# Matmuls without a reader in PE's idle time, constant rows shared between DMA and ACT, and a new order of the work

## The edit

- Before chosen steps of PE, ahead of the first `scores` and behind the last `pv`, it puts matmuls of a constant (256 columns each) into a PSUM bank that nothing reads then: 22 ahead of the first step, and elsewhere as many as fit into the idle time that the plan foresees.
- DMA copies the constant rows to tiles 1 to 4. For tiles 5, 6 and 7 ACT sets them, rows 64 to 127, in six operations; the load of q for these tiles waits for that.
- Durations and starting times in the plan's tables are new, and the choice of the next step may wait a little (`PATIENCE`) for a more pressing one.
- All bonuses are new, and so is the engine that normalises a chunk: in the first stage Pool, ACT, Pool, DVE, DVE in place of DVE, DVE, Pool, Pool, ACT; in the last one Pool, Pool, DVE, DVE, Pool in place of DVE, DVE, ACT, DVE, Pool.

```diff
-DMA_TIME = dict(save=0.9, load=0.64, max_rows=0.2, store=0.3, fill=1.8)
+DMA_TIME = dict(save=0.9, load=0.64, max_rows=0.2, store=0.3, fill=2.75)
...
-WEIGHTS_AT, WT_AT, TANH_AT, VALUES_AT = 4.3, 8.3, 4.3, 4.3
-X_AT = [3.3, 4.9, 7.5, 8.5, 9.5]
+WEIGHTS_AT, WT_AT, TANH_AT, VALUES_AT = 4.9, 8.4, 5.2, 4.9
+X_AT = [3.85, 6.5, 9.2, 10.0, 11.0]
+
+FILLERS_FIRST, FILLER_TIME, FILLER_LEAST, FILLER_MARGIN = 22, 0.11, 0.4, 0.2
+
+PATIENCE = {"DVE": 0.03, "ACT": 0.06, "Pool": 0, "PE": 0.06, "SP": 0.0}
...
-FIRST_NORMED_BY = ["DVE", "DVE", "Pool", "Pool", "ACT"]
-LAST_NORMED_BY = ["DVE", "DVE", "ACT", "DVE", "Pool"]
+FIRST_NORMED_BY = ["Pool", "ACT", "Pool", "DVE", "DVE"]
+LAST_NORMED_BY = ["Pool", "Pool", "DVE", "DVE", "Pool"]
...
-FILLS = [(1, 3), (4, 4)]
+FILLS = [(1, 3), (4, 1)]
+SET_BY_ACT = [5, 6, 7]
+SET_AT = 5.2
...
+    def idle_matmuls(self):
...
+        steps = [node for node in self.items if self.nodes[node]["engine"] == "PE"]
+        first = next(k for k, (name, _) in enumerate(steps) if name == "scores")
+        last = max(k for k, (name, _) in enumerate(steps) if name == "pv")
+        counts, end = {}, 0.0
+        for k, node in enumerate(steps):
+            idle = self.began[node] - end
+            if k and (k < first or k > last) and idle > FILLER_LEAST:
+                counts[node] = int((idle - FILLER_MARGIN) / FILLER_TIME)
+            end = self.ended[node]
+        counts[steps[0]] = FILLERS_FIRST
+        return counts
...
         while ready:
-            first = min(start(node) for node in ready)
-            node = max((node for node in ready if start(node) == first), key=lambda node: way[node] + nodes[node]["urgent"] + SOONER.get(node[0], 0.0))
+            starts = {node: start(node) for node in ready}
+            node = min(ready, key=starts.get)
+            engine, until = self.engine(*node), starts[node] + PATIENCE[self.engine(*node)]
+            node = max((node for node in ready if starts[node] <= until and self.engine(*node) == engine),
+                       key=lambda node: way[node] + nodes[node]["urgent"] + SOONER.get(node[0], 0.0))
+            first = starts[node]
...
+                    if i in SET_BY_ACT and part == 0:
+                        sp.wait_ge(*after("set_rows", (i, 1)))
...
+                elif step == "set_rows":
+
+                    i, which = n
+                    act.wait_ge(consts_set, 11)
+                    rows = slice(P // 2, P)
+                    stack = (q_stack, k_stack)[which][rows, i].rearrange("r h t -> r (h t)").bitcast(f32)\
+                        .rearrange("r (m t) -> r m t", t=P // 2)
+                    if which:
+                        nc.scalar.activation(stack, ones_bf[rows].bitcast(f32).unsqueeze(1).to_broadcast([P // 2, H, P // 2]),
+                                             ACT.Copy).then_inc(done(step, n), 1)
+                    else:
+                        nc.scalar.activation(stack, causal[rows, 0:1, P // 2:P].to_broadcast([P // 2, H, P // 2]), ACT.Copy,
+                                             scale=0.0).then_inc(done(step, n), 1)
...
             for step, n in plan.steps_of("PE"):
+                for _ in range(plan.fillers.get((step, n), 0)):
+                    mm(EXP[EXP_BANKS - 1][:, 0:2 * P].rearrange("p (m t) -> p m t", t=P), ident_bf[:], causal[:, 0:2])
```

More of the change, by code:

```diff
@@ L40 @@
        ("rounder", "DVE", 0.15, 0.07, None), ("sum", "DVE", 0.15, 0.135, None), ("rounded", "DVE", 0.15, 0.135, None),
-       ("xq", "DVE", 0.15, 0.135, None), ("xqT", "PE", 0.17, 0.1, TAKE), ("xqT_copy", "ACT", 0.17, 0.107, FREE),
-       ("y", "PE", 0.15, 0.45, TAKE)]
+       ("xq", "DVE", 0.15, 0.135, None), ("xqT", "PE", 0.15, 0.06, TAKE), ("xqT_copy", "ACT", 0.17, 0.107, FREE),
+       ("y", "PE", 0.15, 0.27, TAKE)]
 FIRST = [("a_" + s, *rest) for s, *rest in FFN] + [
@@ L45 @@
     ("b_var", "Pool", 0.2, 0.0, None), ("b_rstd", "Pool", 0.55, 0.1, None), ("b_nmr", "DVE", 0.17, 0.0, None),
-    ("b_normed", "ACT", 0.08, 0.4, None), ("b_zT", "PE", 0.2, 0.23, TAKE), ("b_zT_copy", "ACT", 0.17, 0.107, FREE),
-    ("b_qk", "PE", 0.2, 0.95, TAKE), ("b_p1", "ACT", 0.17, 0.214, None), ("b_m1", "PE", 0.1, 0.2, None),
-    ("b_p2", "ACT", 0.17, 0.214, None), ("b_m2", "PE", 0.1, 0.2, None), ("b_p3", "ACT", 0.17, 0.214, FREE),
+    ("b_normed", "ACT", 0.08, 0.4, None), ("b_zT", "PE", 0.2, 0.12, TAKE), ("b_zT_copy", "ACT", 0.17, 0.107, FREE),
+    ("b_qk", "PE", 0.15, 0.45, TAKE), ("b_p1", "ACT", 0.17, 0.214, None), ("b_m1", "PE", 0.1, 0.14, None),
+    ("b_p2", "ACT", 0.17, 0.214, None), ("b_m2", "PE", 0.1, 0.14, None), ("b_p3", "ACT", 0.17, 0.214, FREE),
     ("save", "ACT", 0.42, 0.0, None)]
@@ L66 @@
 BIAS_STEPS = 5
-WEIGHTS_AT, WT_AT, TANH_AT, VALUES_AT = 4.3, 8.3, 4.3, 4.3
-X_AT = [3.3, 4.9, 7.5, 8.5, 9.5]
[L70 to L73, removed]
+WEIGHTS_AT, WT_AT, TANH_AT, VALUES_AT = 4.9, 8.4, 5.2, 4.9
+X_AT = [3.85, 6.5, 9.2, 10.0, 11.0]
+FILLERS_FIRST, FILLER_TIME, FILLER_LEAST, FILLER_MARGIN = 22, 0.11, 0.4, 0.2
+PATIENCE = {"DVE": 0.03, "ACT": 0.06, "Pool": 0, "PE": 0.06, "SP": 0.0}
+URGENT = [327.3, 125.1, 782.2, 19.0, -117.6]
+URGENT_WEIGHTS = 451.3
+URGENT_LAST = [-0.3, -0.8, 190.0, 436.3, -185.6]
+ENGINES_AT = dict(DVE=3.85, Pool=4.2, PE=4.2, ACT=5.3, SP=9.0)
 FIRST_CHUNKS = [(0, 1), (1, 1), (2, 2), (4, 2), (6, 2)]
 FIRST_BANKS = ["misc", "exp0", "exp1", "misc", "misc"]
-FIRST_NORMED_BY = ["DVE", "DVE", "Pool", "Pool", "ACT"]
-LAST_NORMED_BY = ["DVE", "DVE", "ACT", "DVE", "Pool"]
+FIRST_NORMED_BY = ["Pool", "ACT", "Pool", "DVE", "DVE"]
+LAST_NORMED_BY = ["Pool", "Pool", "DVE", "DVE", "Pool"]
 ATTENTION = [0, 1, 2, 4, 3, 6, 5, 7]
@@ L81 @@
 LAST_BANKS = ["misc", "misc", "misc", "top0", "top1"]
-SOONER = {"o_recip": -2.9, "save": 1.0, "exp": 30.5, "o_copy": 39.9, "b_v_copy": -39.3, "back": -1.2,
-           "scores": 10.8, "pv": -12.7, "max_rows": 14.8, "b_v": 15.7, "products": 12.0, "o_norm": 6.8, "maxT_copy": -10.0, "b_p2": -31.8, "t_proj": 41.0, "split": 40.6, "a_xqT": 37.7, "a_y": 11.8, "bias_row": 2.2, "bias": 42.8, "values_one": 4.7, "wT": 51.5, "t_y": -13.6, "fill": 51.0, "t_onT": 7.7}
-FILLS = [(1, 3), (4, 4)]
+SOONER = {"o_copy": 8.2, "b_v_copy": 44.7, "back": 52.5, "scores": 54.2, "max_rows": 33.0, "products": 60.6,
+           "b_p2": 33.9, "fill": 26.1, "b_qk": 23.9, "maxT": 56.4, "top": -32.2, "t_x2": 5.1, "b_m2": -5.5, "o_recip": -6.2, "t_onT": 35.2, "b_zT": 43.4, "split": -36.9, "b_p1": 0.6, "exp": -2.0, "t_out": 52.3, "load": 8.9, "save": -8.1, "wT_copy": -20.5, "a_xqT": -13.9, "bias_row": 36.3, "bias": -3.6}
+FILLS = [(1, 3), (4, 1)]
+SET_BY_ACT = [5, 6, 7]
+SET_AT = 5.2
 SHARED_LOADS = [0]
@@ L99, in __init__ @@
         self.items = self.ordered()
+        self.fillers = self.idle_matmuls()
         self.number, total = {}, {}
@@ L184, in describe @@
         for g, (i0, n) in enumerate(FILLS):
-            self.step("fill", g, "SP", 1.8, [], least=6.9)
+            self.step("fill", g, "SP", 1.8, [], least=8.5)
         fill_of = {i: g for g, (i0, n) in enumerate(FILLS) for i in range(i0, i0 + n)}
+        for i in SET_BY_ACT:
+            for which in range(2):
+                self.step("set_rows", (i, which), "ACT", 1.05, [], least=SET_AT)
+                self.also("load", (i, 0), ("set_rows", (i, which)))
+        self.in_turn([("set_rows", (i, which)) for i in SET_BY_ACT for which in range(2)])
         tops, exps, groups = [], [], []
```

## The program it belongs to

```python
x = L0_attn_x                                   # 16 x 512 x 128, float32
x = x + 0.5 * _L0_ffn_ref(_layernorm(x), weight, bias, delta_w, delta_act)
x = x + _L0_attn_ref(_layernorm(x), Wq, Wk, Wv, Wo)    # 16 heads of 8
x = x + 0.5 * _L0_ffn_ref(_layernorm(x), weight, bias, delta_w, delta_act)

# attention
logits = einsum('bhqd,bhkd->bhqk', q, k) * 8 ** -0.5, masked above the diagonal
out = softmax(logits) @ v, heads joined, @ Wo.T
# feed-forward
y = einsum('bsd,od->bso', quant(x, delta_act), quant(weight, delta_w)) + bias
# quant, in blocks of 32: scale = 2 ** (floor(log2(amax)) - 2) * 2 ** (0.5 * tanh(4 * delta));
# values over scale are clipped to 6 and rounded to the 4-bit grid
```

## The kernel as it stood

| What | Before |
|---|---|
| time, median of 3 runs (lowest to highest) | 145.92 us (145.09 to 147.79) |
| the profiled execution: its own time, span of the slowest core | 146.9 us, 145.3 us (core 5) |
| spans of the eight cores | 141.5 to 145.3 us |
| busy share of the span: PE, DVE, ACT, POOL | 72%, 71%, 48%, 37% |
| copies of constant rows by DMA | 2 x 672 KB and 2 x 896 KB |
| DMA busy share, 0 to 5, 5 to 10, 20 to 30, 30 to 36 us | 0.31, 0.67, 0.73, 0.29 |
| DMA rate, 20 to 30 us | 131 GB/s |
| PE busy, 5 to 10, 10 to 20, 20 to 30, 30 to 36 us | 1.09, 1.89, 7.06, 2.31 us |
| granted clock, 30 to 36, 44 to 60, 120 to 130, 130 to 140 us | 0.99, 1.00, 1.00, 0.74 |
| the chain that ended last: PE, DMA, DVE, issue | 41%, 19%, 15%, 12% |

### One profiled run, no edit

The page is one execution under the profiler, slowest core; times in us unless marked ns, Lnnn a source line. Parts: engine busy times, 40 slices in busy tenths (PEclk is TensorE's granted clock), DMA queues, the critical chain, the costliest instruction groups (busy, mean ns, idle before and its releaser), DMA issues.

```text
span 145.3 us, 4514 instructions; the slowest of 8 cores (141.5 to 145.3 us)
## 1 busy us (share of the span) xinstructions
PE 104.6 (72%) x1379; PEld 73.7 (51%) x1379; DVE 102.7 (71%) x310; ACT 69.6 (48%) x157; POOL 53.1 (37%) x128
## 2 busy tenths in 40 slices
PE   0021164780895988798999999999999999873332
PEld 0010052550673555265667766676777788642220
DVE  5798977942072988879889779887910269987871
ACT  4040024411515327323888546976697999533110
POOL 7747088605104024322625333431153582431200
PEclk9999999999569999999999999999999999999555
DMA  2488877733575752761440000000000000000111
GB/s 39 127 195 171 176 158 133 136 64 88 131 191 169 190 159 83 182 172 53 145 149 7 5 3 5 0 8 3 7 0 8 9 0 5 0 5 18 38 36 54
DMA packets 12279, 11.33 MB, mean 78 GB/s; under 512 B 7504, under 2 KB 10320, under 8 KB 12256
## 3 DMA queue, kind: packets, MB, share of 16 engines
q1 hardware_dynamic: 5272, 9.18, 25.8%
q10 hardware_dynamic: 6984, 1.87, 5.5%
HBM read 5.64 MB, written 2.10 MB: 53 GB/s over the span
## 4 chain that ended last, share of the span: by engine, by line
PE 41%; DMA 19%; DVE 15%; issue 12%; POOL 5%; ACT 2%; ACTq 2%; SPq 1%; DVEq 1%; POOLq 0%
PE top L880 14%; PE exp L880 12%; PE pv L880 11%; DMA q_stack<-max_T 8%; DMA qk_scratch<-qk_parts 6%; DMA k_stack<-qk_scratch 3%; DMA delta<-L_ffn_delta_w 2%; POOL normed L559 2%; DVE exponent L833 2%; POOL rstd L551 2%; ACTq L659 1%; DVE stats L770 1%; PE misc L1023 1%; DVE amax L797 1%; ACT qk_parts L596 1%
## 5 line engine op out<-in xcount | busy, mean ns | idle before, releaser
L857 DVE TENSOR_REDUCE neg_max<-top 128x1 f32<-128x384 f32 (+3 forms) x88 | 51.2, 634 | 10.3 <-PE top L880 9.8
L678 ACT ACTIVATE probs<-exp 128x512 f32<-128x512 f32 (+1 forms) x88 | 44.1, 571 | 14.2 <-PE exp L880 9.9
L880 PE MATMUL top<-k_stack,q_stack 128*128 128x128 bf16 (+3 forms) x128 | 30.5, 309 | 2.7 <-DMA k_stack<-qk_scratch 2.2
L574 POOL TENSOR_SCALAR_AFFINE_SELECT probs<-probs 128x512 f32<-128x512 f32 x32 | 20.3, 638 | 32.9 <-ACT probs L678 30.7
L880 PE MATMUL exp<-q_stack,k_stack 128*128 128x128 bf16 x320 | 26.7, 219 | 1.2 <-DMA q_stack<-max_T 1.2
L880 PEld LDWEIGHTS exp<-q_stack,k_stack 128*128 128x128 bf16 x320 | 19.8, 98 | 7.9 <-issue 5.5
L880 PE MATMUL pv<-probs,values 128*9 128x128 f32 x640 | 23.5, 273 | 0.4 <-POOL probs L574 0.3
L880 PE MATMUL top<-causal,ident_bf 128*128 128x128 bf16 (+2 forms) x88 | 22.1, 252 | 0.0
L880 PEld LDWEIGHTS top<-k_stack,q_stack 128*128 128x128 bf16 x128 | 11.5, 102 | 11.2 <-issue 8.7
L880 PEld LDWEIGHTS pv<-probs,values 128*9 128x9 f32 x640 | 14.4, 90 | 5.2 <-issue 3.5
L581 POOL CAST max_parts<-neg_max 128x16 bf16<-128x16 f32 x8 | 1.6, 196 | 21.0 <-DVE neg_max L857 21.0
(11 more groups left out here) (142 smaller groups left out, 163.1 us busy)
## 6 DMA issues: line engine op xcount, KB each, us to landing
q_stack<-qk_scratch SPq DMA_DIRECT2D x8, 288.0 KB
k_stack<-qk_scratch SPq DMA_DIRECT2D x22, 96.0 KB
qk_scratch<-qk_parts ACTq DMA_DIRECT2D x3, 384.0 KB, 6.2
q_stack<-q_stack SPq DMA_DIRECT2D x1, 896.0 KB
k_stack<-k_stack SPq DMA_DIRECT2D x1, 896.0 KB
q_stack<-q_stack SPq DMA_DIRECT2D x1, 672.0 KB
k_stack<-k_stack SPq DMA_DIRECT2D x1, 672.0 KB
x_in<-L_attn_x SPq DMA_DIRECT2D x3, 128.0 KB, 2.8
```

Source lines behind the costliest of these rows:

```text
L574: G.affine_select(out=own, in_=own, compare_op=ALU.is_ge, fill=0.0, base=0, pattern=[[0, HG], [1, P]], channel_multiplier=-1).then_inc(don ...
L678: nc.scalar.activation(probs[:, group % GROUPS_KEPT, start:start + width], EXP[scores.index(n) % len(EXP)][:, 0:width], ACT.Exp, scale=SCALE)\
L857: V.tensor_reduce(neg_max[:, i, heads[0]:heads[0] + BANKS_EACH * len(heads)], by_bank[:, :, 0:len(heads) * width].rearrange("p b (h k) -> ...
L880: return nc.tensor.matmul(out, lhsT, rhs, start=start, stop=True, skip_group_check=True)
```

## Measured

Run time went down by 1.3%.

The changed kernel took 144.47 us (median of 4 runs, 143.87 to 144.84), against 146.32 us of the kernel before (145.09 to 147.79). The ratio is 0.9872 with a 95% interval of 0.9826 to 0.9917: 1.3% faster. The gain is 1.85 us, where 4.8 us was forecast; the time lies 0.3 us inside the upper end of the range. In a later set of runs the same kernel took 143.30 us, ratio 0.9807 (0.9745 to 0.9869), which is 2.8 us less than before. The sets have different times for the kernel before, so sets are compared by ratio.

What follows compares the result with a forecast made beforehand. PE bounds the long middle, so only its start and the tail could move: store minus 3, ACT plus 0.5, maxima minus 0.5, clock minus 0.7 and 0.6, order minus 0.5; minus 4.8 of 145.92 gives 141.1 us, range 138.0 to 144.8.

Steps and rivals of the forecast that it cites:

- The store, minus 3 us: First store of q and k parts, before the attention: with fewer copies, about 3.5 us instead of 6.81; minus 3 us.
- The six ACT operations that set constant rows, plus 0.5 us: ACT, first stage: about 1.1 us each, 6.6 in all, fitting its idle time; perhaps 0.5 us delay for steps behind.
- The clock, minus 0.7 us ahead of the attention and minus 0.6 in the last stage: PE, both ends: matmuls without a reader keep the clock up; minus 0.7 us before attention, minus 0.6 in the last 6.
- The new order, minus 0.5 us, uncertain in sign: New order of steps and normalising moved from DVE to Pool: should bring about 0.5 us, uncertain in sign.
- The transfer of the maxima's rows, minus 0.5 us: Transfer of the maxima's rows, 5.13 us in the profile before: should gain minus 0.5 us.
- The way to the other side: First stage: early matmuls and six ACT operations delay the chain, cancel the store's gain; about 147 us; slower, chance 0.06.

## Looking back

### Why the prediction was wrong

The forecast was 141.1 us, 4.8 us less than before; measured was 1.85 us less (144.47 against 146.32 us), and 2.8 us less by the ratio of a later set. The direction was right, the size was not.

**The main cause.** The first stage has two bounds, and each held a different set of cores. One is the copies of constant rows, which lengthen the first store of q and k parts on cores that reach it early. The other is the landing of the feed-forward layer's bias, which is loaded at the start: 2.9 to 7.4 us after its issue, different from core to core and from execution to execution. The change took the first bound away. But it moved the normalising of the first chunk to Pool and placed it there behind the step that waits for the bias, so late cores gained nothing at this store. On the slowest core the normalising began at 9.85 us although its inputs were ready at 6.01. The cores that used the bias at 5.5 to 6.1 us ended at 137.7 to 139.8 us, 2.3 to 4.4 us under the median core of the kernel before; those that used it at 7.9 to 9.6 us ended at 139.1 to 143.3, and the slowest of these sets the time. With only that one pair of Pool's steps swapped the kernel took 141.40 us, against 143.30 for the changed kernel in the same set (ratios 0.9711 and 0.9807, so 1.4 us), and 0.9637 of the kernel before in another set. Both lie near the forecast's 0.967 (141.1 of 145.92 us), but the terms did not come out as forecast, as told below, so that is in part luck.

Two things go beside this. That the bias of the slowest core landed 7.4 us after its issue, later than on any core of the kernel before (6.6), is chance of that execution; its last weight landed late too (5.0 us after its issue, 2.7 at the least on any core), and no run separates the two. And the slowest core lost more time behind the first store: PE waited 2.15 us for a load of k that stands in its program ahead of the first `scores`. In a second profile of the changed kernel the three slowest cores had a wait of 1.6 to 1.7 us there, and in the profile of the same set with the steps swapped no core had it; in another set one core still had one of 1.5 us. That this is how the swap gains more than it moves the store is argued, not shown.

From slowest core to slowest core the span fell by 2.0 us (145.3 to 143.3). The first products came 0.7 us earlier (39.7, then 39.0), the way from there to the first `scores` took 1.5 us more (15.7, then 17.2), from there to the last `pv` 2.2 us less (73.1, then 70.9), and the rest 0.6 less. The forecast had its gain in the first part.

**The store, minus 3 us: the step that failed.** The prediction took the first store's 6.81 us on the slowest core's chain, saw that the copies shared the DMA engines with it, and took the whole shortening as the kernel's gain. The mechanism was right: with the fewer copies ACT went on 3.4 us or less after that store on every core. What failed was to carry it from one core to the time. In the kernel before this already took only 3.0 to 3.1 us on five of eight cores. After the change the slowest core was another one, whose store was issued at 29.0 us instead of 26.2; ACT went on at 32.3 us instead of 33.1, so 0.8 us came of the 3. With all constant rows put back on DMA the changed kernel took 0.9859 of the time before, no measurable difference from 0.9872 and 0.9807; with the pair of Pool's steps swapped too, the copies cost 2.6 us (ratios 0.9891 against 0.9711). So the 3 us were nearly right as the worth of the copies, and hidden behind the other bound. The Trainium skill states, in "DMA: Bandwidth & Descriptors", section "Issuing engines are not separate DMA queues", that DMAs started by different engines run on the same 16 DMA engines and interleave. The traces agree: the store is issued by ACT, the copies by SP, and beside all the copies it took 8.45 us.

**The six ACT operations that set constant rows, plus 0.5 us: right.** They took 1.05 us each. With the pair of steps swapped, cores that used the bias at 6.5 us issued their first store at 25.1 to 25.3 us with these operations, and at 24.7 to 24.8 with DMA copies in their place.

**The clock, minus 0.7 us ahead of the attention and minus 0.6 in the last stage: right in kind; the second gave half its size.** In the last stage the granted clock rose from 0.74 to 1.00 (130 to 140 us) and from 0.50 to 0.85 (140 us on), and the stretch from the last `pv` to the end fell from 16.8 to 16.2 us. Without any matmul that has no reader it is 16.4 to 16.5 us, so the clock gave 0.3 us and the order 0.4. Ahead of the attention a weight's transposition took 273 instead of 421 ns on most cores, though not on the slowest one, where it took 421 still. The first `scores` came about 2 us forward at equal landing of the bias. That is more than forecast, but how much of it reached the slowest core stays open: with these matmuls taken out ahead of the attention the kernel took 144.78 us, ratio 0.9869. The Trainium skill says in "TensorE: Matmul & The Clock Gate", section "What's actually happening", that the throttled state is the default and that activity releases it; the 421 and 273 ns agree.

**The new order, minus 0.5 us, uncertain in sign: the second step that failed.** It gave 0.4 us in the last stage, but the place of the bias step lost 1.4 us, which the swap gives back.

**The transfer of the maxima's rows, minus 0.5 us: not seen.** In the kernel before the first `scores` began 4.4 to 5.4 us after this transfer was issued, and on the slowest core PE waited 0.5 us for it. After the change they began 6.5 to 8.6 us after it, behind other products of PE. What the transfer alone took is not separated.

**The way to the other side** named matmuls and ACT operations that would stand ahead of real steps. The right kind of fault was named on the wrong engines: taking the early matmuls out gained nothing, while one Pool step stood in the way.

### What to carry to other kernels

When a program runs on several cores and the slowest counts, read every core, not only the one that the page shows: here each of two bounds held a different set of cores, and removing one brought 0.8 us of the 3 expected of it. A step whose input lands at an uncertain time should stand in its engine's program behind all steps that are ready without it; a plan made from one measured landing does not see this.

Two changes that each seem worth nothing can be worth much together. As ratios to the kernel before: with all constant rows by DMA and the bias step first 0.9859; with only the steps swapped 0.9891; with only fewer copies 0.9872 and 0.9807 (two sets); with both 0.9637 and 0.9711. So an undo that costs nothing does not show that a part is useless.

### What the runs showed of the hardware

The bias, a load issued at 2.0 us on every core, landed between 2.9 and 7.4 us later. On one and the same core it differed from profile to profile: from 3.1 to 7.4 us on core 0, from 3.0 to 6.4 on core 7. In both profiles of the changed kernel it was late (5.6 to 7.4) on cores 0, 2, 4 and 6. The last load of a weight took 2.7 to 5.0 us and those of the deltas 2.3 to 5.2. No run here shows what decides it.

Before the first change of level that a trace records, the granted clock reads 1.00 although PE is not at full speed: in the kernel before it is 1.00 from 5 to 20 us on all cores, and the transpositions at 7.8 to 11.0 us take 417 to 421 ns, as against 273 ns at 8.2 us on core 1 of the changed kernel, with the same reading. Early in a trace the duration of a known operation is the better witness.
